# One source-row tile in twelve fetched by ScalarE and VectorE by column copies from features held in SBUF

## The diff under test

A batch has 4 tiles in place of 5, so a loop iteration has 12 tiles and T is 3228 (269 iterations a layer). In the last batch of an iteration GpSimd gathers only 3 tiles. For the twelfth tile the transposed features of all nodes stay in SBUF (`feat_all`, 98 x 12,544), and ScalarE and VectorE copy one 96 x 1 column per lane into `col_rows`, at a column number loaded into a register from 16-bit indices that a DMA has put on one partition, at most 32 to a load. ScalarE copies 104, 96 and 88 columns an iteration in layers 0, 1 and 2, VectorE the other 24, 32 and 40. `col_rows` has two sides, so the copies may run up to two iterations ahead of TensorE. In layers 0 and 1 TensorE multiplies the columns with `W_msg` and adds the product onto the edge term in PSUM; in layer 2 it transposes them, and VectorE copies the result beside the gathered rows. ScalarE's copies of flags and digits go: VectorE reads both in place. The transposed features no longer go through DRAM. Loops with the two sides are written out in pairs, with 3 iterations ahead and 2 behind, and TensorE's node loops are written out in full. The core of the diff:

```diff
-SB = 5
+SB = 4
...
+MAX_REGS = 32
+ACT_COLS = [[(0, 40), (40, 72), (72, 104)], [(0, 32), (32, 64), (64, 96)], [(0, 32), (32, 64), (64, 88)]]
+DVE_COLS = [(104, 128), (96, 128), (88, 128)]
+HEAD, TAIL = 3, 2
+PAIRS = (ITERS - HEAD - TAIL) // 2
+COL_R, COL_C = RING - 1, SB - 1
+POOL_TILES = [SB - (r == COL_R) for r in range(RING)]
...
+        idx_row = sb("idx_row", [1, P], I16)
+        col_rows = sb("col_rows", [D, 2, P])
...
-        feat_t = sb("feat_t", [D, NRING, NB * P])
-        prev_t = sb("prev_t", [D + 2, NRING, NB * P])
+        feat_all = sb("feat_all", [D + 2, NPAD])
...
+        def sided_loop(eng, body):
+            for i in range(HEAD):
+                body(i, i % 2, i == 0, i < 2, False)
+            with eng.Fori(0, PAIRS) as j:
+                body(j * 2 + HEAD, 1, False, False, False)
+                body(j * 2 + (HEAD + 1), 0, False, False, False)
+            for i in range(ITERS - TAIL, ITERS):
+                body(i, i % 2, False, False, i == ITERS - 1)
...
+        feat_cols = feat_all[:, :].rearrange("d (p t) -> d t p", t=NT)
+        def node_tile(rows, i, q, c, n=1):
+            return feat_cols[0:rows, bass.ds((i * NRING + q) * NB + c, n), :]
+        def copy_columns(kind, copy, side, begin, end):
+            for first in range(begin, end, MAX_REGS):
+                stop = min(first + MAX_REGS, end)
+                _, cols = nc.values_load_multi_w_load_instructions(
+                    idx_row[0:1, first:stop], engines=[kind], min_val=0, max_val=N - 1,
+                    skip_runtime_bounds_check_because="src holds node numbers")
+                for lane, col in zip(range(first, stop), cols):
+                    last = copy(col_rows[:, side, lane:lane + 1], feat_all[0:D, bass.ds(col, 1)])
+            return last
...
+            def load_idx(i, begin, end, loaded):
+                lanes = src_low[begin:end, bass.ds((i * (RING * SB) + (COL_R * SB + COL_C)) * 2, 1)]
+                with nc.allow_non_contiguous_dma("one index of each lane"):
+                    sp.dma_start(idx_row[0:1, begin:end], lanes.rearrange("p o -> o p")).then_inc(loaded, 16)
...
-                            sp.wait_ge(gathered[k][r], (i + 1) * 16 * SB)
+                            sp.wait_ge(gathered[k][r], (i + 1) * 16 * POOL_TILES[r])
+                            sp.sem_inc(idx_turn, 1)
                             load_src(k, (i + 1) * RING + r, r)
+                            sp.wait_ge(act_copied[k], i * RING + r + 1)
+                            sp.sem_inc(idx_turn, 1)
+                            load_idx(i + 1, *ACT_COLS[k][r], act_idx_loaded[r])
+                            if r == 1:
+                                sp.wait_ge(dve_copied[k], i + 1)
+                                sp.sem_inc(idx_turn, 1)
+                                load_idx(i + 1, *DVE_COLS[k], dve_idx_loaded)
...
-                        for c in range(SB):
+                        for c in range(POOL_TILES[r]):
...
-                            pe.wait_ge(combined[k], (i - 1) * RING + r + 1)
+                            pe.wait_ge(scanned[k] if r == COL_R else combined[k], (i - 1) * RING + r + 1)
                         for c in range(SB):
+                            joined = (r, c) == (COL_R, COL_C)
                             last = nc.tensor.matmul(term[r][:, c * D:c * D + D],
                                                     attr_ring[0:DE0, r, c * P:c * P + P], w[:, :],
-                                                    start=True, stop=True)
+                                                    start=True, stop=not joined)
+                        if r == COL_R:
+                            pe.wait_ge(act_copied[k], (i + 1) * RING)
+                            pe.wait_ge(dve_copied[k], i + 1)
+                            last = nc.tensor.matmul(term[r][:, COL_C * D:COL_C * D + D], col_rows[:, side, :],
+                                                    MSG_W[k][:, :], start=False, stop=True)
...
+                    if r == COL_R:
+                        pe.wait_ge(act_copied[k], (i + 1) * RING)
+                        pe.wait_ge(dve_copied[k], i + 1)
+                        nc.tensor.transpose(turned_ps[:, 0:D], col_rows[:, side, :], ident[0:D, 0:D])
...
-                        if not first:
-                            act.wait_ge(scanned[k], b - RING + 1)
-                        source = keep_mul[:, bass.ds(b * SB, SB)]
-                        if k == 2:
-                            copy = nc.scalar.copy(keep_ring[:, r, :], source)
-                        else:
-                            copy = nc.scalar.activation(keep_ring[:, r, :], source, ACT.Identity,
-                                                        bias=far_below[:, 0:1], scale=FLT_MAX)
-                        if k == 0:
-                            copy = nc.scalar.copy(digit_ring[:, r, :, :], digits[:, :, bass.ds(b * SB, SB)])
-                        copy.then_inc(keep_copied[k], 1)
                         if k == 2:
                             act.wait_ge(hid_mm, b + 1)
                             if not first:
                                 act.wait_ge(term_ready[2], b - RING + 1)
-                            nc.scalar.activation(hid_ring[0:D, r, 0:HALF * P], hid_ps[0][0:D, :], ACT.Relu,
-                                                 bias=b3_sb[:, 0:1])
-                            nc.scalar.activation(hid_ring[0:D, r, HALF * P:SB * P],
-                                                 hid_ps[1][0:D, 0:(SB - HALF) * P], ACT.Relu,
+                            nc.scalar.activation(hid_ring[0:D, r, :], hid_ps[0:D, 0:SB * P], ACT.Relu,
                                                  bias=b3_sb[:, 0:1]).then_inc(hid_ready, 1)
-                edge_loop(act, body)
+                        act.wait_ge(act_idx_loaded[r], (k * ITERS + i + 1) * 16)
+                        if not early:
+                            act.wait_ge(term_ready[k], (i - 2) * RING + COL_R + 1)
+                        act.sem_inc(act_turn, 1)
+                        copy_columns(mybir.EngineType.Activation, nc.scalar.copy, side, *ACT_COLS[k][r]
+                                     ).then_inc(act_copied[k], 1)
+                act.wait_ge(feat_t_ready[k], NBATCHES)
+                sided_loop(act, body)
...
-                        dve.wait_ge(keep_copied[k], b + 1)
...
-                        dve.wait_ge(gathered[k][r], (i + 1) * 16 * SB)
-                        v.tensor_tensor(flat(rows_ring[:, r]), term[r][:, 0:BD], flat(rows_ring[:, r]), join
+                        dve.wait_ge(gathered[k][r], (i + 1) * 16 * POOL_TILES[r])
+                        cols = POOL_TILES[r] * D
+                        mixed = rows_ring[:, r, 0:POOL_TILES[r], :]
+                        if k == 2 and r == COL_R:
+                            v.tensor_copy(rows_ring[:, r, COL_C, :], turned_ps[:, 0:D]).then_inc(cols_kept, 1)
+                            dve.wait_ge(cols_kept, i + 1)
+                            cols, mixed = BD, rows_ring[:, r]
+                        v.tensor_tensor(flat(mixed), term[r][:, 0:cols], flat(mixed), join
                                         ).then_inc(combined[k], 1)
...
+                            row = rows_ring[:, r, c, :]
+                            if k < 2 and (r, c) == (COL_R, COL_C):
+                                row = term[r][:, c * D:c * D + D]
                             v.scalar_tensor_tensor(out=state_ring[:, r, c, :], in0=before_this,
-                                                   scalar=keep_ring[:, r, c:c + 1], in1=rows_ring[:, r, c, :],
+                                                   scalar=keep[:, bass.ds(b * SB + c, 1)], in1=row,
                                                    op0=op0, op1=op1
                                                    ).then_inc(state_step[k] if c < SB - 1 else scanned[k], 1)
-                edge_loop(dve, body)
+                        if r == 0:
+                            dve.wait_ge(dve_idx_loaded, (k * ITERS + i + 1) * 16)
+                            if not early:
+                                dve.wait_ge(term_ready[k], (i - 2) * RING + COL_R + 1)
+                            dve.sem_inc(dve_turn, 1)
+                            copy_columns(mybir.EngineType.DVE, v.tensor_copy, side, *DVE_COLS[k]
+                                         ).then_inc(dve_copied[k], 1)
+                sided_loop(dve, body)
```

More of the change, by code:

```diff
@@ L33 @@
 I32 = mybir.dt.int32
+I16 = mybir.dt.int16
 P = 128
@@ L65 @@
 FAR = float(1 << 20)
-assert NT % (NB * NRING) == 0 and NITERS > 3 and ITERS > 3
+assert NT % (NB * NRING) == 0 and NITERS > 3 and ITERS == HEAD + 2 * PAIRS + TAIL and HEAD % 2 == 1
 def gnn_program(nc, x, src, dst, ea32, ea17, w1_msg, w1_root, w1_edge, w2_msg, w2_root, w2_edge,
@@ L84, in gnn_program @@
         running = dram("running", [P * T + 1, D])
-        feat_dram = [dram(f"feat_dram{k}", [D, NPAD]) for k in range(3)]
         node_row_dram = dram("node_row_dram", [HI, P], I32)
```

(137 more changed lines are left out.)

20 lines of the change are left out of this document (4 added, 16 removed).

## What the kernel has to compute

```python
h = jnp.maximum(_layernorm(x), 0.0)
# twice (layers 0 and 1), with weights W1_*, W2_* and c the input of the layer:
msg = c[src] @ W_msg + edge_attr_32 @ W_edge           # [E, 96]
agg = jax.ops.segment_max(msg, dst, num_segments=N)    # no edge: 0
c = jax.nn.leaky_relu(agg + c @ W_root + b)
x = x + c
h = jnp.maximum(_layernorm(x), 0.0)
# once (layer 2)
w = jax.nn.relu(edge_attr_17 @ W1.T + b1) @ W2.T + b2  # [E, 96]
agg = jax.ops.segment_sum(w * h[src], dst, num_segments=N)
x = x + jax.nn.relu(h @ Ws.T + bs + agg @ Wn.T + bn)
```

## The kernel as it stood

| | before |
|---|---|
| time, median of 3 runs | 12693.19 us (12686.68 to 12696.26) |
| profiled execution | 12695.24 us, span 12693.5 us |
| GpSimd (POOL) | 75% busy |
| TensorE (PE) | 56% busy |
| VectorE (DVE) | 43% busy |
| ScalarE (ACT) | 10% busy |
| DMA | 92 GB/s mean |

### Profiler output for the unedited kernel

The page is one execution under the profiler, slowest core; times in us unless marked ns, Lnnn a source line. Parts: engine busy times, 40 slices in busy tenths (PEclk is TensorE's granted clock), DMA queues, the critical chain, the costliest instruction groups (busy, mean ns, idle before and its releaser), DMA issues.

```text
span 12693.5 us, 138414 instructions
## 1 busy us (share of the span) xinstructions
PE 7050.8 (56%) x26735; PEld 5559.1 (44%) x26735; DVE 5483.7 (43%) x13723; ACT 1285.8 (10%) x4110; POOL 9494.2 (75%) x9989
## 2 busy tenths in 40 slices
PE   5455455455455533333333333347777777777777
PEld 4444444444444533333333333335555555555545
DVE  6555555555555333333333333343333333333332
ACT  1000000000000000000000000011111111111111
POOL 5777777777777677777777777767777777777777
PEclk5555555555555555555555555555555555555555
DMA  3333333333333333333333333333333333333333
GB/s 114 92 92 92 92 92 92 92 92 92 92 92 92 107 92 92 92 92 92 92 92 92 92 92 92 92 106 86 86 86 86 86 86 86 86 87 86 86 87 93
DMA packets 980877, 1162.54 MB, mean 92 GB/s; under 512 B 504974, under 2 KB 752752, under 8 KB 980602
## 3 DMA queue, kind: packets, MB, share of 16 engines
q0 software_dynamic: 319200, 490.93, 19.1%
q1 hardware_dynamic: 661546, 671.36, 15.7%
q10 hardware_dynamic: 112, 0.04, 0.0%
HBM read 651.86 MB, written 509.46 MB: 91 GB/s over the span
## 4 chain that ended last, share of the span: by engine, by line
POOL 38%; issue 32%; DMA 15%; DVE 14%; POOLq 1%; PE 0%; DVEq 0%; ACT 0%; ACTq 0%; SPq 0%
POOL rows_ring L453 36%; DMA rows_ring<-table,src_ring 14%; DVE state_ring L979 10%; DVE rows_ring L964 4%; POOL agg L488 2%; POOLq L263 0%; PE bank L543 0%; DVEq L963 0%; DVE act_t L858 0%; PE bank L518 0%; DMA agg<-running,row_ring 0%; DMA resid<-in_x 0%; POOLq L451 0%; DMA fix_vals<-running,fix_row 0%; DMA running<-fix_vals,fix_row 0%
## 5 line engine op out<-in xcount | busy, mean ns | idle before, releaser
L453 POOL DMA_INDIRECT rows_ring<-table,src_ring x9675 | 9175.9, 948 | 3045.8 <-issue 2741.9
L598 PE MATMUL bank<-w_edge_sb,attr_ring 32*128 32x96 f32 x12900 | 3149.3, 426 | 2463.3 <-DMA attr_ring<-in_ea 2462.2
L964 DVE TENSOR_TENSOR rows_ring<-bank,rows_ring 128x480 f32<-128x480 f32 x1935 | 1272.9, 658 | 6403.2 <-DMA rows_ring<-table,src_ring 6403.2
L598 PEld LDWEIGHTS bank<-w_edge_sb,attr_ring 32*128 32x128 f32 x12900 | 2841.7, 324 | 2706.1 <-issue 2615.2
L979 DVE SCALAR_TENSOR_TENSOR state_ring<-state_ring,keep_ring,rows_ring 128x96 f32<-128x96 f32 x9675 | 3112.8, 322 | 445.3 <-DVE rows_ring L964 126.6
L616 PE MATMUL bank<-attr_ring,w_h_sb 18*96 18x512 f32 x1290 | 1297.0, 1106 | 932.4 <-DMA attr_ring<-in_ea 930.2
L606 PE MATMUL bank<-lo_hot,hi_hot 128*98 128x128 bf16 x3225 | 496.4, 319 | 2016.9 <-DVE hi_hot L958 2016.9
L629 PE MATMUL bank<-w_e_sb,hid_ring 97*128 97x96 f32 x6450 | 1579.1, 432 | 0.0
L629 PEld LDWEIGHTS bank<-w_e_sb,hid_ring 97*128 97x128 f32 x6450 | 1423.7, 329 | 178.8 <-issue 178.8
L606 PEld LDWEIGHTS bank<-lo_hot,hi_hot 128*98 128x98 bf16 x3225 | 360.2, 194 | 2172.5 <-DVE hi_hot L958 2172.3
L761 ACT ACTIVATE keep_ring<-keep_mul,far_below 128x5 f32 (+1 forms) x1290 | 385.5, 299 | 7625.2 <-DVE state_ring L979 7624.7
(11 more groups left out here) (101 smaller groups left out, 1078.5 us busy)
## 6 DMA issues: line engine op xcount, KB each, us to landing
running<-state_ring SPq DMA_DIRECT2D x1935, 240.0 KB, 2.0
rows_ring<-table,src_ring POOLq DMA_INDIRECT x9675, 2.5
attr_ring<-in_ea SPq DMA_DIRECT2D x1290, 80.0 KB, 2.2
src_ring<-in_src SPq DMA_DIRECT2D x1935, 2.5 KB, 1.7
attr_ring<-in_ea SPq DMA_DIRECT2D x645, 45.0 KB
feat_dram<-feat_t SPq DMA_DIRECT2D x42, 336.0 KB, 3.5
prev_t<-feat_dram SPq DMA_DIRECT2D x42, 336.0 KB, 3.7
table<-store SPq DMA_DIRECT2D x28, 336.0 KB, 2.3
```

Source lines behind the costliest of these rows:

```text
L453: pool.indirect_dma_start(rows_ring[:, r, c, :], None, table[k][:, :], bass.IndirectOffsetOnAxis(ap=src_ring[:, r, c:c + 1], axis=0),).the ...
L598: last = nc.tensor.matmul(term[r][:, c * D:c * D + D], attr_ring[0:DE0, r, c * P:c * P + P], w[:, :], start=True, stop=True)
L964: v.tensor_tensor(flat(rows_ring[:, r]), term[r][:, 0:BD], flat(rows_ring[:, r]), join).then_inc(combined[k], 1)
```

## Measured

Slower: a run takes 108.9% more time than it did.

The changed kernel takes 26,509.4 us (median; 26,497.6 to 26,515.3) where the kernel before takes 12,692.2 us: 2.089 times as long, 95% interval 2.086 to 2.091. The prediction was 11,800 us.

A forecast was written before the change was run, and what follows sets the result against it. GpSimd's gathers were taken to bound the edge phases, about 12,123 us, with 570 us for the rest. From 12,693 us, 1000 us came off for fewer gathers and 110 us were added: 11,800 us, range 11,620 to 12,700.

The forecast's parts named there:

- What set the pace before: Edge phases: GpSimd's gathers bound them at 1.253 us each; 798 fewer save 1000 us.
- What a column copy costs: ScalarE, edge phases: neighbouring copies overlap, so about 0.10 us a column, 10.4 us for 104.
- What a register load costs: ScalarE, each iteration: four register loads, unpriced, must fit into the 3.4 us left beside the copies.
- The sum of ScalarE's iteration: Edge phases: 10.4 us of copies within the gathers' 13.8 us, leaving 3.4 us for four register loads.
- VectorE's room: Edge phases: VectorE has room to copy 24 to 40 columns an iteration.
- The strongest way to the slower side: ScalarE: register-addressed copies do not overlap, 0.19 us each, 15,740 us in all; chance of any slower outcome 0.25.
- The other parts of the change: Edge phases: shorter batches and one more index load add some tens of us.

## Looking back

### Why the prediction was wrong

**What set the pace before: right.** The prediction said that GpSimd's gathers, at 1.253 us each, bound the edge phases, and that 8877 of them in place of 9675 are worth 1000 us if the rest keeps up. With the column copies kept but the registers loaded only once a layer, the kernel took 11,738 us, 0.923 of before; the sum of gathers alone had given 8877 x 1.253 + 570 = 11,690 us.

**What a column copy costs: right.** It was put at 0.10 us on ScalarE, from a lone copy of 0.19 us less the 0.09 us by which two neighbours overlapped in the trace before. Measured: 32 in 3.06 us, 0.095 us each. The Trainium skill, "ScalarE: Activation LUTs", section "What ACT_TABLE_LOAD costs", says that ACTIVATEs that follow each other overlap by about 93 ns; the trace agrees, with 0.09 us.

**What a register load costs: the step that failed.** The column numbers have to be loaded into registers before the copies can use them. The sum of ScalarE's iteration left 3.4 us for the four register loads, "for which no row has a price", and went on as if they fitted. They last 0.218 us a number: 104 numbers take 22.7 us in layer 0, and nothing else runs on ScalarE meanwhile. With copies the iteration takes 34.5 us there and 32.1 us in layer 1, where the gathers need 13.8. This is the main cause of the measured outcome: on ScalarE, 288 numbers in one iteration of each of the three layers x 0.218 us x 269 = 16,890 us of loads, in a row with 7,360 us of copies. Loading the registers once a layer took the time from 26,509 to 11,738 us; no other part of the change costs anything near that. An open price should have gone into the range as a bound: the change was lost as soon as ScalarE needed over 15.0 us an iteration, that is (15.0 - 10.4)/104 = 0.044 us a number in layer 0, which is little more than the 37 ns of a single register operation in the changed kernel.

**VectorE's room: short by the same term.** The prediction gave VectorE 24 to 40 columns and did not count their loads. Before the change VectorE was busy 0.72 us a tile in layer 0, so 8.6 us for twelve. In the changed kernel its 24 columns add 5.4 us of idle time for the load and 2.8 us of copies. That makes about 16.8 us an iteration (an estimate from these numbers), also above 15.0: moving columns from ScalarE to VectorE would not have saved the change with 16-bit loads.

**The 16 bits: not seen at all.** The prediction did not treat the width of the indices as a cost. With 32-bit numbers and all else as in the change, a load of 32 fell from 6.98 to 1.97 us and the kernel to 14,766 us. Of the 14,771 us between the changed kernel and the one that loads once a layer, 11,743 are thus the 16-bit form. Giving each 16-bit number a word of its own changed nothing (26,466 us), so it is the type and not the packing. The Trainium skill, "Runtime: NRT & Kernel Launch", section "Instruction fetch mechanics", gives about 200 ns a register for the loads that the runtime itself inserts, which read HBM, and names no type. The loads here read SBUF: the 16-bit ones come near that figure, with 218 ns, and the 32-bit ones do not, with 61.

**Even 32-bit loads are too slow** for this split of the work: 3 x (1.97 + 3.06) = 15.1 us of loads and copies an iteration in layer 1 exceed the 13.8 of the gathers, and 17.1 us were measured. A split with fewer columns on 32-bit loads was not run. The rest is mostly a stall of about 3 us in each pass through the pair of iterations (5.18 us idle where a load accounts for 1.98), visible in the changed kernel too (9.90 where the load takes 6.98). It stands where the loop starts its next pass. Instructions are one candidate: the profile's instruction queue moved 16.56 MB in the changed kernel and with 32-bit loads, and 0.30 MB in the kernel that loads once a layer, whose timeline in layer 1 has no such gap. The Trainium skill, "Runtime: NRT & Kernel Launch", section "Instruction fetch mechanics", says that a taken branch to code outside the fetched window waits for a transfer of that code. The stall was not isolated by a run, and no run here shows whether that is its cause.

**The strongest way to the slower side: the wrong mechanism.** It had copies that do not overlap when a register gives their address, at 0.19 us each, 15,740 us in all. They overlapped, 32 in 3.06 us; the direction came from the loads. The range, 11,620 to 12,700 us, had no place for that.

**The other parts of the change: right, they do next to nothing.** The prediction gave shorter batches and one more index load some tens of us. With all twelve tiles gathered, no index transfers for columns and everything else of the change kept, the kernel took 12,729.9 us, 1.0009 of before; 9684 x 1.253 + 570 = 12,704 had been the sum of gathers.

### What to carry to other kernels

Where a compute instruction takes its address from data through a register, as the column copies here do, the load of that register is work of the engine's sequencer which no busy row counts: look for it in the chain of waits (here "ACTq", 62%). Price it per number before moving a gather onto compute engines, and load 32-bit values: 0.061 us against 0.218 us for 16-bit ones here. A cost for which the profile has no row is not a cost that fits; work out the price at which the change turns, and widen the range unless something bounds it below that.

### What the runs showed of the hardware that was not expected

- The narrower integer made a register load on ScalarE 3.5 times as long (6.98 against 1.97 us for 32 numbers), on VectorE 3.1 times (medians over loads of several lengths, 6.47 against 2.10 us).
- The register operation that sets a copy's address is free on ScalarE (32 copies in 3.06 us with it and without it) and, it seems, not on VectorE: its copies took 3019.9/25,824 = 0.117 us each with it and 1644.9/25,824 = 0.064 us where the addresses were set once a layer (a kernel whose loop bodies are shorter too).
- TensorE's granted clock was 0.50 (1.2 GHz) in the kernel before and 1.00 (2.4 GHz) in the changed kernel and with all twelve tiles gathered, yet the fp32 edge products of 96 columns took 426, 425 and 429 ns. Why the clock differs was not followed; between the kernel before and the one with all twelve tiles gathered it moved no time (1.0009).
